# Attention units rotated across three engines, and the list of whole tiles made on GpSimd

## The diff under test

In each engine's loop the order within a unit is turned round. On VectorE unit k now begins with the division of unit k-1 and ends with the shift of unit k+1. On TensorE the first half of the scores' transposes comes ahead of the projection and of the transposed quotient, the second half behind them, and the output product behind that. On ScalarE the first exponential comes ahead of the copy of the transposed quotient, and the copies of k (`spread_k`) are split 6 and 2 instead of 3 and 5. The list of whole tiles, made before by VectorE in unit 59 on one partition, is made by GpSimd in units 57 and 59 with one tile on each partition, and goes through DRAM in two small transfers to one partition.

```diff
@@ sync, loop over b
+                if b == BATCHES - 2:
+                    sp.wait_ge(full_set, 1)
+                    sp.dma_start(whole_rows, whole_i[0:FULL_TILES, :]).then_inc(full_out, 16)
+                    sp.wait_ge(full_out, 16)
+                    sp.dma_start(tile_i[:, 0:FULL_TILES], whole_rows.unsqueeze(0)).then_inc(full_ready, 16)
@@ tensor, loop over k
+                turn_scores(k, 0)
+                if k % 2 and (k + 5) // 2 < BATCHES:
+                    project((k + 5) // 2)
                 if k >= 1:
                     turn_attn(k - 1)
-                if k % 2 and (k + 5) // 2 < BATCHES:
-                    project((k + 5) // 2)
+                turn_scores(k, 1)
+                if k >= 1:
+                    output(k - 1)
                 if k % 2 == 0 and k // 2 + 1 < BATCHES:
                     make_v(k // 2 + 1)
-                if k >= 1:
-                    output(k - 1)
...
-                turn_scores(k, 0)
-                turn_scores(k, 1)
                 if k + 2 < UNITS:
                     masks(k + 2)
...
@@ vector, ahead of the loop and in it (the new order; the old one is above)
             maximum(0)
+            shift(0)
...
+                if k >= 1:
+                    invert(k - 1)
+                if g0 is not None:
+                    add_places(g0)
+                if k >= 1:
+                    divide(k - 1)
+                if k + 1 < UNITS:
+                    maximum(k + 1)
                 if g0 is not None:
                     pick_places(g0)
-                shift(k)
                 if g2 is not None:
                     scale_score(g2)
+                if k % 2 == 0 and (k + 4) // 2 < BATCHES:
+                    swap_halves((k + 4) // 2)
+                if k % 2 and (k + 5) // 2 < BATCHES:
+                    rotate_sin((k + 5) // 2)
                 if g0 is not None:
                     sum_places(g0)
+                if g2 is not None:
+                    add_score(g2)
                 if k >= 1:
                     add_residual(k - 1)
                 if g2 is not None:
+                    top_score(g2)
                 if k >= 1:
                     deviation_parts(k - 1)
                 if g2 is not None:
+                    find_top(g2)
+                if k % 2 and (k + 5) // 2 < BATCHES:
+                    rotate_cos((k + 5) // 2)
...
-                if k == 4 * FULL_GROUPS + 7:
-                    full_tiles()
...
                 if k >= 1:
                     deviation(k - 1)
                 if g2 is not None:
+                    key_experts(g2)
+                    top_key(g2)
                 if k >= 1:
                     add_eps(k - 1)
                 if g2 is not None:
                     one_hot(g2)
-                divide(k)
+                if k + 1 < UNITS:
+                    shift(k + 1)
@@ scalar, loop over k
+                exponentials(k, 0)
                 if k >= 1:
                     copy_turned(k - 1)
-                if k % 2 and (k + 3) // 2 < BATCHES:
-                    spread_k((k + 3) // 2, 0, 3)
+                exponentials(k, 1)
+                if k % 2 == 0 and k >= 2 and k // 2 + 1 < BATCHES:
+                    spread_k(k // 2 + 1, 6, HALF)
+                if k % 2 == 0 and k // 2 + 1 < BATCHES:
+                    copy_v(k // 2 + 1)
                 if k >= 8 and k % 4 == 0:
                     positions((k - 8) // 4)
+                if k % 2 and (k + 3) // 2 < BATCHES:
+                    spread_k((k + 3) // 2, 0, 6)
...
-                exponentials(k, 0)
-                exponentials(k, 1)
...
@@ gpsimd
+            def whole_tiles():
+                fill = base[:, (FULL_GROUPS - 1) % 2]
+                counts, cum = whole[:, 0, 4:12], whole[:, 3, 4:12]
+                pool.wait_ge(base_ready, FULL_GROUPS)
+                nc.gpsimd.tensor_scalar(filled[:, :], fill, 1.0 / P, -(P - 1) / (2.0 * P), ALU.mult, ALU.add).then_inc(full_step, 1)
+                pool.wait_ge(full_step, 1)
...
+            def whole_columns():
...
+                nc.gpsimd.tensor_scalar(whole_i[:, 2:3], past1[:, 1], cfs("part_rows"), float(EXPERTS * REGION), ALU.add, ALU.min).then_inc(full_set, 1)
...
             for k in range(UNITS):
                 if k % 2 == 0 and (k + 4) // 2 < BATCHES:
                     add_halves((k + 4) // 2)
+                if k == 4 * FULL_GROUPS + 5:
+                    whole_tiles()
+                elif k == 4 * FULL_GROUPS + 7:
+                    whole_columns()
                 if k >= 1:
                     normalise(k - 1)
```

More of the change, by code:

```diff
@@ L37 @@
 PAD_TILE = 24
+ROUND = float(3 << 22)
 W1_RING = 8
@@ L65 @@
 NF = _layout(CF, [("cos", SEQ), ("sin", SEQ), ("ident", P), ("centre", P), ("own8", HALF), ("tok", ROWS),
-                  ("rev", 8), ("first", 8), ("part", 1), ("half", 1), ("upto", 64), ("before", 64), ("tile", TILES)])
+                  ("rev", 8), ("first", 8), ("part", 1), ("part_rows", 1), ("whole_at", 8), ("half", 1), ("upto", 64), ("before", 64), ("tile", TILES)])
 NB = _layout(CB, [("ident", P), ("mask", 2 * WIN), ("below", P), ("ones", P)])
@@ L94, in constants @@
     put(f, CF, "part", p[:, None])
+    put(f, CF, "part_rows", float(P) * p[:, None])
+    put(f, CF, "whole_at", ROUND - REGION // P * np.arange(8)[None])
     put(f, CF, "half", -0.5)
@@ L123, in layer @@
         routed = nc.dram_tensor("routed_rows", [EXPERTS * REGION + P, ROW], F32).ap()
+        whole_rows = nc.dram_tensor("whole_rows", [FULL_TILES, 3], I32).ap()
         k_rows = nc.dram_tensor("k_rows", [2, SEG + SEQ, 2 * SIDE], F32).ap()
@@ L177, in layer @@
         over, tiles8 = sb("over", [1, 8, 64]), sb("tiles8", [1, 8])
-        full8, cum_full8, taken8, rest8 = sb("full8", [1, 8]), sb("cum_full8", [1, 8]), sb("taken8", [1, 9]), sb("rest8", [1, 8])
+        taken8, rest8 = sb("taken8", [1, 9]), sb("rest8", [1, 8])
+        filled, rounded, whole = sb("filled", [P, 8]), sb("rounded", [P, 8]), sb("whole", [P, 4, 12])
+        whole_jump, whole_past = sb("whole_jump", [P, 8]), sb("whole_past", [P, 2, 8])
+        past4, past2, past1 = sb("past4", [P, 2, 4]), sb("past2", [P, 2, 2]), sb("past1", [P, 2, 1])
+        whole_i = sb("whole_i", [P, 3], I32)
+        full8, cum_full8 = whole[0:1, 0, 4:12], whole[0:1, 3, 4:12]
         cum_prod, cum8, jump8 = sb("cum_prod", [1, 8, 8]), sb("cum8", [1, 8]), sb("jump8", [1, 8])
@@ L181, in layer @@
         tile_e, tile_j, tile_row = sb("tile_e", [1, TILES]), sb("tile_j", [1, TILES]), sb("tile_row", [1, TILES])
-        tile_e_i, tile_w1_i, tile_row_i = (sb(n, [1, TILES], I32) for n in ("tile_e_i", "tile_w1_i", "tile_row_i"))
+        tile_i = sb("tile_i", [1, TILES, 3], I32)
+        tile_e_i, tile_w1_i, tile_row_i = (tile_i[:, :, i] for i in range(3))
         rows_in = sb("rows_in", [P, RING, ROW])
@@ L222, in layer @@
         row_out = [sem(f"row_out{i}") for i in range(ROWS)]
-        full_step, full_ready = sem("full_step"), sem("full_ready")
+        full_step, full_set, full_out, full_ready = sem("full_step"), sem("full_set"), sem("full_out"), sem("full_ready")
         table_step, table_ready, pad_at_ready, pads_out = sem("table_step"), sem("table_ready"), sem("pad_at_ready"), sem("pads_out")
@@ L307, in _ @@
                 if b == BATCHES - 1:
-                    sp.wait_ge(full_ready, 1)
+                    sp.wait_ge(full_ready, 16)
                     for i in range(ROWS):
@@ L529, in _ @@
                     scores(k + 2)
-            pe.wait_ge(full_ready, 1)
+            pe.wait_ge(full_ready, 16)
             pe.wait_ge(w2_in, 16)
@@ L656, in add_places @@
                     dve.wait_ge(base_ready, g)
+                if g == FULL_GROUPS + 1:
+                    dve.wait_ge(full_step, 1)
                 ranks = M1[:, RANK_AT:RANK_AT + 40]
@@ L695, in row_column @@
                 return dve.tensor_scalar(tile_row_i[:, lo:hi], tile_row[:, lo:hi], float(EXPERTS * REGION), None, ALU.min)
[L697 to L723, removed]
             def tail(t):
@@ L760, in tail @@
                     dve.wait_ge(table_step, 4)
+                    dve.wait_ge(full_ready, 16)
                     dve.tensor_reduce(tiles8[:, :], over[:, :, :], AX.X, ALU.add).then_inc(table_step, 1)
-                    dve.tensor_tensor(taken8[:, 0:8], full8[:, :], cum_full8[:, :], ALU.subtract).then_inc(table_step, 1)
+                    dve.tensor_tensor(taken8[:, 0:8], full8, cum_full8, ALU.subtract).then_inc(table_step, 1)
                 elif t == 15:
@@ L768, in tail @@
                     dve.wait_ge(table_step, 8)
-                    dve.tensor_tensor(taken8[:, 0:8], taken8[:, 0:8], full8[:, :], ALU.min).then_inc(table_step, 1)
+                    dve.tensor_tensor(taken8[:, 0:8], taken8[:, 0:8], full8, ALU.min).then_inc(table_step, 1)
                 elif t == 17:
@@ L853, in _ @@
                 g2 = (k - 6) // 4 if k >= 6 and k % 4 == 2 else None
-                g3 = (k - 7) // 4 if k >= 7 and k % 4 == 3 else None
```

(73 more changed lines are left out.)

## The computation

```python
q = _split_heads(x @ Wq, h); kv = _split_heads(x @ Wkv, h)
q = q * cos + _rotate_half(q) * sin          # and kv likewise
...
kvs_ccs = jnp.concatenate([kvs[:, :-1], kvs[:, 1:]], axis=2)
lsim = jnp.einsum('csmd,csnd->csmn', qs_ccs, kvs_ccs)   # causal mask on the own segment
attn1 = jax.nn.softmax(lsim, axis=-1)
out1 = jnp.einsum('csij,csjd->csid', attn1, kvs_ccs)
out1 = _merge_heads(out1, b, h) @ Wo + bo               # segment 0 has Wo0, bo0
...
x = _layernorm(x + attention)
expert_id = jnp.argmax(x @ wr + br, axis=-1)
h = gelu(x @ w1[e] + b1[e]);  y = h @ w2[e] + b2[e]     # e = expert_id of the token
x = _layernorm(x + y)
```

## Where the time went without the edit

| what | value |
|---|---|
| median of 3 runs | 483.89 us (483.22 to 485.6) |
| profiled execution, its own time | 484.77 us |
| profiled execution, span of the trace | 482.5 us |
| busy over the span: TensorE, VectorE, ScalarE, GpSimd | 91%, 85%, 59%, 70% |
| mean granted TensorE clock | 0.983 |
| maximum of the scores (L575), mean of one | 1212 ns |
| shift (L581), mean of one | 1214 ns |
| residual (L603), statistics (L607, L611), eps (L615), one each in the timeline near 207 to 209 us | 0.29, 0.29, 0.17, 0.14 us |
| reciprocal (L589), division (L595), sine (L560), in the same place | 0.26, 0.29, 0.67 us |
| eight transposes in 300 to 320 us, where the clock was 0.83 | up to 1.80 us, against 0.93 before |

### One profiled run, no edit

One profiled execution on the slowest core, in us unless ns is written; L12 is line 12 of the kernel. 1 busy time (PEld: TensorE's weight loads), 2 busy tenths in 40 slices (PEclk: granted clock), 3 DMA queues, 4 the chain that ended last, 5 costly groups with the idle time before them and its releaser, 6 DMA issues.

```text
span 482.5 us, 21953 instructions
## 1 busy us (share of the span) xinstructions
PE 441.0 (91%) x7770; PEld 328.5 (68%) x7771; DVE 408.6 (85%) x1426; ACT 284.1 (59%) x823; POOL 336.3 (70%) x460
## 2 busy tenths in 40 slices
PE   3899999999999999999999999778999999999980
PEld 2456656565656566566666565458999999999980
DVE  5499999999999999999999999785778877777771
ACT  3567666765676666667666666426555565556640
POOL 2444577678877877887877788455778877676773
PEclk9999999999999999999999999799999999999996
DMA  6734233533343334334434433257889998888810
GB/s 201 191 65 103 66 85 76 122 74 91 79 108 90 85 91 108 87 83 97 100 85 90 108 78 74 49 136 239 248 219 262 260 265 238 233 239 239 232 40 0
DMA packets 85470, 64.36 MB, mean 133 GB/s; under 512 B 41506, under 2 KB 73060, under 8 KB 85376
## 3 DMA queue, kind: packets, MB, share of 16 engines
q1 hardware_dynamic: 68736, 28.45, 25.3%
q10 hardware_dynamic: 12288, 26.05, 19.8%
q0 software_dynamic: 4352, 8.60, 5.0%
HBM read 49.18 MB, written 14.34 MB: 132 GB/s over the span
## 4 chain that ended last, share of the span: by engine, by line
PE 61%; ACT 13%; DVE 9%; issue 6%; DMA 5%; ACTq 2%; SPq 1%; POOL 1%; POOLq 0%; DVEq 0%
PE T L485 13%; PE S L475 12%; ACT k_own L951 8%; PE T L400 8%; PE M L414 5%; PE S L390 5%; PE M L358 5%; ACT prob_t L942 3%; PE M L449 2%; PE M L448 2%; PE S L378 2%; PE M L445 2%; DVE neg_max L575 2%; PE M L422 2%; DMA k_rows<-v_own 2%
## 5 line engine op out<-in xcount | busy, mean ns | idle before, releaser
L976 ACT ACTIVATE hidT<-S,w_tile 128x128 f32<-128x128 f32 x284 | 81.2, 368 | 56.0 <-PE S L475 53.4
L951 ACT ACTIVATE k_own<-k_pad,cf_sb 128x256 f32<-128x256 f32 x256 | 108.7, 503 | 2.4 <-POOL k_pad L1061 2.4
L942 ACT ACTIVATE prob_t<-T 128x512 f32<-128x512 f32 x128 | 69.6, 595 | 51.9 <-PE T L400 51.8
L1121 POOL DMA_INDIRECT out<-done_rows,token_i x71 | 71.6, 1009 | 19.1 <-issue 15.6
L575 DVE TENSOR_REDUCE neg_max<-S 128x16 f32<-128x1024 f32 x64 | 77.6, 1212 | 3.0 <-PE S L390 3.0
L485 PE MATMUL T<-w_sb,hidT 128*128 x568 | 77.0, 278 | 2.2 <-ACT hidT L976 1.6
L1088 POOL DMA_INDIRECT routed_rows<-row,place_i x64 | 68.8, 1075 | 13.8 <-issue 11.3
L581 DVE TENSOR_TENSOR below_max<-S,neg_max 128x1024 f32<-128x1024 f32 x64 | 77.7, 1214 | 0.1
L475 PE MATMUL S<-rowsT,w_tile 128*128 128x128 f32 x568 | 75.8, 276 | 0.0
L1074 POOL TENSOR_TENSOR rstd<-veps,cf_sb 128x1 f32<-128x1 f32 x64 | 36.3, 568 | 55.3 <-DVE veps L615 55.0
L485 PEld LDWEIGHTS T<-w_sb,hidT 128*128 128x128 f32 x568 | 69.0, 192 | 4.1 <-issue 3.3
(11 more groups left out here) (120 smaller groups left out, 706.4 us busy)
## 6 DMA issues: line engine op xcount, KB each, us to landing
w_tile<-w_with_b ACTq DMA_DIRECT2D x71, 322.0 KB
v_own<-k_rows SPq DMA_DIRECT2D x128, 72.0 KB, 2.4
rows_in<-routed_rows SPq DMA_DIRECT2D x71, 66.0 KB
k_rows<-v_rows SPq DMA_DIRECT2D x32, 144.0 KB, 2.9
xT<-x_turned SPq DMA_DIRECT2D x32, 128.0 KB, 2.8
x_in<-in_x SPq DMA_DIRECT2D x32, 128.0 KB, 3.5
out<-done_rows,token_i POOLq DMA_INDIRECT x71, 4.1
routed_rows<-row,place_i POOLq DMA_INDIRECT x64, 2.9
```

The source lines that it names most:

```text
L942: act.activation(prob_t[:, u % 2, 4 * half:4 * half + 4].rearrange("p n q -> p (n q)"), T[:, half], ACT.Exp, scale=SCALE).then_inc(prob_re ...
L951: ins = act.activation(k_own[:, b % 2, h, SEG:], k_pad[:, b % 2, SEG:], ACT.Identity, scale=cfs("own8")[:, h:h + 1])
L976: ins = act.activation(hidT[:, j % 2, c * P:(c + 1) * P], S[:, j % 2, c * P:(c + 1) * P], ACT.Gelu, bias=w1_tile[:, j % W1_RING, FF + c:FF ...
L1121: nc.gpsimd.indirect_dma_start(out=out_rows, out_offset=bass.IndirectOffsetOnAxis(ap=token_i[:, j:j + 1], axis=0), in_=done_rows[:, j], in ...
```

## Forecast, written ahead of the run

The prediction took VectorE as setting the pace in steady attention (busy 19.53 of 20 us). It summed 483.9 + 20 (stall) + 6 (pairs) - 6 (list) = 504, took 502 us since the stall was uncertain, range 483 to 513.

## Measured

Change in run time: +5.0%.

The changed kernel takes 509.25 us (median of 4 runs, 508.12 to 509.85) against 484.08 us for the kernel before in the same comparison. The ratio is 1.0502, 95% interval 1.0472 to 1.0531: slower by 5%. Of the profiled execution the span is 507.8 us, and its own time 509.85 us.

The account below looks back on a forecast made before the run.

Parts of the forecast that it names:

- VectorE sets the pace: Steady part of attention: VectorE busy 19.53 of 20 us, so no order shortens a unit much; it can only add waits.
- In odd units VectorE stands still: Odd units that project: VectorE waits some 0.7 us for TensorE's output product; 29 units, about 20 us.
- The five times that it gave for TensorE: From shift's end: transposes 1.0, projection 1.0, turning attention 0.2, output product about 0.8, semaphores 0.1; given as 3.0 us.
- 5.6 was forecast: Length of an odd unit: 3.0 us on TensorE, then residual, statistics, cosine and shift, about 2.6 us.
- Even units of the steady part: Even units have no projection in the loop and should not stall; no cost was put on them.
- Dependent pairs of short operations: VectorE: about 11 adjacent dependent pairs in four units against 7, about 0.1 us lost each, some 6 us in all.
- The list gives back 6 us: Moving the list to GpSimd removes 4.6 us from VectorE and about 1.6 us of TensorE at half clock.
- half clock: TensorE's stretch at half clock behind the list: about 1.6 us, removed by moving the list to GpSimd.

## Looking back

### Why the prediction was right, and where a term was missing

The main cause of the loss is that the rotated order brings the residual addition late in each unit. The output product that it waits for was moved behind the unit's transposes and, in odd units, behind the projection. VectorE stands still for it 0.54 us in each of the 29 odd units that project, and the next shift, which TensorE needs for the first transposes of its next unit, stands behind it. Shown by run: with the cosine alone moved ahead of the residual addition, so that it fills that wait, the changed kernel takes 495.4 us in place of 509.3, and VectorE's waits for the output product shrink from 15.6 to 1.8 us. With the old order and only the list of whole tiles moved to GpSimd the kernel takes 481.9 us, so the rotation is all of the loss. The wait is somewhat more than half of these 27 us. The rest is longer work of VectorE: with the wait filled, VectorE is busy 19.55 of 20 us, as before (19.53), and yet the kernel takes 13.4 us more than the old order with the new list.

Point by point:

- *VectorE sets the pace, so that no order can shorten a unit much and a new one can only add waits.* No run speaks against the first half: the old order takes 18.98 us for four units (18.86 with the list moved), and every other order that was run takes 20.1 us or more. The second half missed: the new order also made VectorE's own work longer.
- *In odd units VectorE stands still for some 0.7 us, about 20 us in all.* Right in mechanism, a little too large. The trace shows 0.54 us behind the sine and 0.08 us ahead of it, where the sine waits for the projection: 0.62 us in the odd unit, 17.4 us in the 28 odd units between the shifts of units 2 and 58. The chain of waits runs through just the steps that the prediction listed: shift, transposes, projection, transposed quotient, output product, residual addition, next shift. The five times that it gave for TensorE add up to 3.1 us and not to its 3.0; from the end of a shift to the residual addition the trace has 2.84 us (223.94 to 226.78), of which VectorE's other work fills 2.30 us. The odd unit came out at 5.49 us, where 5.6 was forecast. Even units of the steady part do not stall there, as forecast.
- *Dependent pairs of short operations cost some 6 us.* Not measured by itself. Between the shifts of units 2 and 58 the new order takes 29.3 us more than the old one with the new list; after the waits (17.4) and the next point (7.4) 4.5 us are left, by subtraction. The price of one pair agrees with the trace: from the statistics to the next start it is 0.33 us where their aggregation follows at once, and 0.21 us where another operation stands between.
- *The missing step: besides those pairs VectorE's own work was taken as unchanged.* In units that choose experts, two operations grew, because the new order brings them beside GpSimd's two additions for k and q. `keyed`, a small product in the choice of experts, went from 0.19 to 0.65 us in the median; from start to start `keyed` and `at_top`, a comparison ahead of it, together take 0.57 us more than in the old order with the new list, and the 13 such units make 7.4 us. With the addition for q moved later, `keyed` fell back to 0.19 us and the choosing unit from 5.53 to 5.18 us; the time fell from 509.3 to 506.8 us by the medians, within the spread.
- *The list gives back 6 us: 4.6 on VectorE and 1.6 of half clock.* Too large. Alone in the old order it gave 3.3 us by the medians (ratio 0.9957, 0.9928 to 0.9986). Unit 59 did lose 3.9 us and unit 60 1.8 us. But unit 58 grew by 1.0 us, as the list delayed GpSimd's two additions until they ran beside `at_top` and `keyed`, and unit 62 by 2.7 us, as TensorE waited 3.1 us for a load of v. The half-clock stretch did not go either: it came later. What the list is worth inside the rotated order was not tried.

The terms as they came out are 17 for the wait and 12 for VectorE's longer work (7.4 lengthened operations, 4.5 rest), less about 3 for the list, where the prediction had 20, 6 and less 6. The forecast of 502 was short of 509 by the lengthened operations and by what the list did not give, together some 10 us. Part of its closeness is luck: the wait and the pairs were put some 4 us too high, which hid part of that. The direction and the largest term are not luck; they came from following the loop from shift to shift in the timeline of the old order.

Two repairs that looked as good as the one with the cosine failed, and they say what the loop is. Moving the projection ahead of the transposes left the time at 509.2 us: TensorE reaches it only after values and scores, and values wait for the residual addition. So it shortened the odd units behind a choosing unit by 0.50 us and lengthened those behind a short unit by 0.33 us, where the transposes began 0.9 us after the shift's end. Shifting ahead of the residual addition made the kernel slower still, 514.7 us: TensorE then waits for the residual, 32.3 us in 44 waits. Freeing the values from that wait, with the output product in a part of PSUM of its own, was not tried.

### What to carry to other kernels

When two in-order engines are both almost full, a new order is judged by its loops: start at one instruction, follow what it releases on the other engine and what that releases back, add up the times along the way, and compare with the work that the waiting engine has left to do meanwhile. Here the wait was filled with independent work from behind it on the engine that waits (509.3 to 495.4 us); moving a piece of the other engine's work elsewhere gained nothing (509.2 us), since there it stood in a second leg of the loop. A new order also brings other operations of other engines side by side: the lengthened operations are to be looked for there. A stall that is taken off one engine is worth only as much as the next resource to be waited for leaves of it.

### What the runs showed of the hardware that was not expected

A VectorE operation with two SBUF inputs did not run beside a GpSimd addition with two SBUF inputs: `keyed` on 128x32 took 0.19 us in the kernel before (median) and 0.66 us in the kernel after when it began beside the addition of q, and it ended at 222.35 us, 0.05 us after that addition (222.30). A reduction with one input, `top`, took 0.17 us beside the addition of k. The Trainium skill says on the page "SBUF — State Buffer", section "Who interferes with whom", that a VectorE instruction with two SBUF inputs contends with a GpSimd instruction that reads SBUF, and in its section "Summary: rules for kernel authors" that the second to issue is blocked until the first ends. The trace agrees: in all 14 units where `keyed` began beside such an addition, it ended within 0.1 us of the addition's end.

TensorE's granted clock fell to 0.50, the lower of its two levels, late in attention in each of the three kernels told here. In the kernel before, TensorE was busy 0.04 of 3 us from 304 us on, and the granted clock was 0.50 from 307 to 310 us. With the old order and only the list moved to GpSimd it was busy 1.01 of 4 us from 316 us on, and the clock was 0.50 from 320 to 324 us. In the kernel after it was busy 2.97 and 2.79 of 4 us in the two stretches from 342 to 350 us, and the clock was 0.50 from 350 to 354 us. In that kernel it had also been busy only 3.28 of 5 us from 328 us on, and the clock stayed at 1.00. So these traces do not show what decides it; they show that taking the idle 3 us away did not take the half clock away.
